# Exponentials of the edge messages placed in a PSUM bank, and query scratch cut from three banks to two

### What is the reference?

```python
# graph attention: N = 6250 nodes, 200000 edges, H = 8 heads, C = 32
xw = (x @ W).reshape(N, H, C)
e = leaky_relu(a_src[src] + a_dst[dst], 0.2)      # per edge and head
ex = exp(e - m[dst])                              # m: maximum per destination
denom = segment_sum(ex, dst)
msg = xw[src] * (ex / (denom[dst] + EPS))[:, :, None]
out = relu(segment_sum(msg, dst) + bias)
# mix, for every query row: a constant, a linear and a quadratic form of the normalized query
y = A * einsum(qn, qn, kv_mod) + scale**2 * Bc * einsum(qn, kv) + scale**4 * Cc * vsum
out = (y[..., 1:] / y[..., :1]) @ Wproj.T + bproj
```

### What does the change do?

ScalarE writes the exponentials twice: first into a new PSUM bank `p_w`, from which DVE's multiply now takes its second operand, then as before into the last eight columns of each message tile, from which TensorE sums the denominators. The wait for a free message buffer moves for the multiply from ScalarE to DVE, and TensorE waits for the second exponential too. The bank comes from the query scratch, which goes from three banks to two; each four pair sums are now issued in two steps of two, and the other query pieces change their steps. The selection is built as before.

```diff
--- before.py
+++ after.py
@@ -64,10 +64,12 @@
 LIST_TILES = T - 2
 SPAN = 4 * OCT
 TQ = (GROUPS_Q + 1) * GT4
-SCR = 3
+SCR = 2
 FR = 8
-PIECES = ("T0 T1 P000 P001 P002 P003 G0 P010 P011 P012 P013 G1 N0 P020 P021 P022 P023 N1 P030 P031 P032 P033 S0 P100 P101 P102 P103 "
+PIECES = ("T0 T1 P000 P001 P002 P003 G0 P010 P011 P012 P013 G1 P020 P021 P022 P023 N0 P030 P031 P032 P033 N1 S0 P100 P101 P102 P103 "
           "P110 P111 P112 P113 P120 P121 P122 P123 P130 P131 P132 P133 S1 O0 O1").split()
+PAIR_STEPS = (((2, 3), (5, 6), (8, 9), (11, 12)), ((15, 16), (17, 18), (19, 20), (21, 22)))
+WEIGH_STEPS = ((4, 7, 10, 13), (17, 19, 21, 23))
 assert STEPS % OCT == 0 and GROUPS_Q * SPAN + OCT < STEPS and OCT % R == 0
 assert LIST_TILES % 2 == 0 and LIST_TILES * LIST_CHUNKS <= E // CHUNK and CHUNKS % (2 * R) == 0 and CHUNKS * CHUNK >= E and CHUNKS == OCT * (T - 1)
 
@@ -840,6 +842,7 @@
             p_m = [ps(f"p_m{i}", [P, 512], c) for i in range(2)]
             p_scr = [ps(f"p_scr{i}", [P, GW], c) for i in range(SCR)]
             p_y = ps("p_y", [P, GW], c)
+            p_w = ps("p_w", [P, 512], c)
             p_sp = [ps(f"p_sp{i}", [P, 512], c) for i in range(2)]
             q_in = sem("q_in", c)
             act_filled = sem("act_filled", c)
@@ -859,6 +862,7 @@
             dst_spread = sem("dst_spread", c)
             logit_ready = sem("logit_ready", c)
             weight_ready = sem("weight_ready", c)
+            denom_ready = sem("denom_ready", c)
             msg_ready = sem("msg_ready", c)
             msg_summed = sem("msg_summed", c)
             acc_added = sem("acc_added", c)
@@ -999,29 +1003,27 @@
                     slot_free(act, n, name)
                     act.activation(feat[slot(name)][:], bank(name)[:], ACT.Square).then_inc(act_freed, 1)
 
-                def square_pairs(n, g, m):
-                    for h in range(HALF):
-                        square(n, f"P{g}{m}{h}")
-
                 def query(n, k):
                     if k in (0, 1):
                         take_queries(n, k)
                         if k == 1:
                             load(n + 1)
-                    elif k in (2, 4, 9, 11):
-                        square_pairs(n, 0, (2, 4, 9, 11).index(k))
-                    elif k in (15, 17, 21, 22):
-                        square_pairs(n, 1, (15, 17, 21, 22).index(k))
-                    elif k in (7, 10):
-                        take_norm(n, (7, 10).index(k))
-                    elif k in (13, 25):
-                        square(n, f"S{(13, 25).index(k)}")
+                    elif k in (10, 13):
+                        take_norm(n, (10, 13).index(k))
+                    elif k in (14, 23):
+                        square(n, f"S{(14, 23).index(k)}")
+                    for g in range(2):
+                        for m in range(FCH):
+                            if k in PAIR_STEPS[g][m]:
+                                for h in range(2):
+                                    square(n, f"P{g}{m}{2 * PAIR_STEPS[g][m].index(k) + h}")
 
                 def body(s, k, n, last):
                     j = k % R
+                    act.wait_ge(logit_ready, s + 1)
+                    act.activation(p_w[:, 0:TC * H].rearrange("p (u h) -> p u h", u=TC), lg[j % 2][:], ACT.Exp).then_inc(weight_ready, 1)
                     wait(act, msg_summed, s - 1)
-                    act.wait_ge(logit_ready, s + 1)
-                    act.activation(msg[j % 2][:, :, D:ROW], lg[j % 2][:], ACT.Exp).then_inc(weight_ready, 1)
+                    act.activation(msg[j % 2][:, :, D:ROW], lg[j % 2][:], ACT.Exp).then_inc(denom_ready, 1)
                     select_turned(s + 3, (k + 3) // R % 2, (j + 3) % R)
                     if j == 1:
                         load_dst(s - 1 + 2 * R, k // R % 2)
@@ -1076,17 +1078,17 @@
                     dve.scalar_tensor_tensor(out=y_t[g][:], in0=p_y[:], scalar=v_col[:, g:g + 1], in1=r_norm[g][:],
                                              op0=ALU.add, op1=ALU.mult).then_inc(y_scaled, 1)
 
-                def query(k, n, last):
-                    if last is not None and (k == 0 or k == 1 and last < GROUPS_Q - 1):
-                        add_mix(last, k)
+                def query(k, n):
                     if n is None:
                         return
-                    if k in (4, 6):
-                        times_gram(n, (4, 6).index(k))
-                    elif k in (8, 11):
-                        invert_norm(n, (8, 11).index(k))
-                    elif k in (17, 28):
-                        scale_y(n, (17, 28).index(k))
+                    if k in (5, 8):
+                        times_gram(n, (5, 8).index(k))
+                    elif k in (11, 14):
+                        invert_norm(n, (11, 14).index(k))
+                    elif k in (16, 25):
+                        scale_y(n, (16, 25).index(k))
+                    elif k == 28 or k == 29 and n < GROUPS_Q - 1:
+                        add_mix(n, k - 28)
 
                 def body(s, k, n, last):
                     j = k % R
@@ -1110,10 +1112,11 @@
                     dve.tensor_tensor(l[:], l[:], pe3[:, :, H:2 * H], ALU.subtract).then_inc(logit_ready, 1)
                     if not (isinstance(s, int) and s < 2):
                         accumulate(s - 2, j - 2, b)
-                    query(k, n, last)
+                    query(k, n)
                     dve.wait_ge(weight_ready, s + 1)
+                    wait(dve, msg_summed, s - 1)
                     m4 = msg[j % 2][:, :, 0:D].rearrange("p u (h e) -> p u h e", h=H)
-                    dve.tensor_tensor(m4, g3[:, :, 0:D].rearrange("p u (h e) -> p u h e", h=H), msg[j % 2][:, :, D:ROW].unsqueeze(3).broadcast_to([P, TC, H, C]), ALU.mult).then_inc(msg_ready, 1)
+                    dve.tensor_tensor(m4, g3[:, :, 0:D].rearrange("p u (h e) -> p u h e", h=H), p_w[:, 0:TC * H].rearrange("p (u h) -> p u h", u=TC).unsqueeze(3).broadcast_to([P, TC, H, C]), ALU.mult).then_inc(msg_ready, 1)
 
                 select(0, 0)
                 rounds(dve, body)
@@ -1140,6 +1143,7 @@
                 def aggregate(s, j):
                     wait(pe, acc_added, s - 1)
                     pe.wait_ge(msg_ready, s + 1)
+                    pe.wait_ge(denom_ready, s + 1)
                     pe.wait_ge(sel_ready, s + 1)
                     for u in range(TC):
                         mm = pe.matmul(p_m[j % 2][:, 0:ROW], sel[j][:, u, :], msg[j % 2][:, u, :], start=(u == 0), stop=(u == TC - 1))
@@ -1153,9 +1157,9 @@
                         mm = pe.transpose(bank(f"T{g}")[:, t * P:(t + 1) * P], qs[:, t, g * P:(g + 1) * P], ident[:])
                     mm.then_inc(act_filled, 1)
 
-                def sum_pairs(n, g, m):
+                def sum_pairs(n, g, m, half):
                     pe.wait_ge(act_freed, act_count(n, f"T{g}"))
-                    for h in range(HALF):
+                    for h in range(2 * half, 2 * half + 2):
                         name = f"P{g}{m}{h}"
                         rows = slice(h * C, (h + 1) * C)
                         bank_free(pe, n, name)
@@ -1199,24 +1203,24 @@
                     mm.then_inc(dve_filled, 1)
 
                 def query(n, k):
-                    pairs = {2: (0, 0), 4: (0, 1), 9: (0, 2), 11: (0, 3), 15: (1, 0), 17: (1, 1), 21: (1, 2), 22: (1, 3)}
-                    sums = {6: (0, 0), 8: (0, 1), 12: (0, 2), 14: (0, 3), 18: (1, 0), 20: (1, 1), 24: (1, 2), 26: (1, 3)}
                     if k in (0, 1):
                         turn_queries(n, k)
-                    elif k in pairs:
-                        sum_pairs(n, *pairs[k])
-                    elif k in sums:
-                        weigh(n, *sums[k])
-                    elif k in (3, 5):
-                        gram(n, (3, 5).index(k))
-                    elif k in (7, 10):
-                        norm(n, (7, 10).index(k))
-                    elif k in (13, 25):
-                        sum_far(n, (13, 25).index(k))
-                    elif k in (16, 27):
-                        weigh_rest(n, (16, 27).index(k))
-                    elif k in (30, 31):
-                        project(n, k - 30)
+                    for g in range(2):
+                        for m in range(FCH):
+                            if k == WEIGH_STEPS[g][m]:
+                                weigh(n, g, m)
+                            if k in PAIR_STEPS[g][m]:
+                                sum_pairs(n, g, m, PAIR_STEPS[g][m].index(k))
+                    if k in (4, 7):
+                        gram(n, (4, 7).index(k))
+                    elif k in (10, 13):
+                        norm(n, (10, 13).index(k))
+                    elif k in (14, 23):
+                        sum_far(n, (14, 23).index(k))
+                    elif k in (15, 24):
+                        weigh_rest(n, (15, 24).index(k))
+                    elif k in (26, 27):
+                        project(n, k - 26)
 
                 def body(s, k, n, last):
```

### What did one profiled run look like?

One profiled execution on the slowest core, in us unless ns is written; L12 is line 12 of the kernel. 1 busy time (PEld: TensorE's weight loads), 2 busy tenths in 40 slices (PEclk: granted clock), 3 DMA queues, 4 the chain that ended last, 5 costly groups with the idle time before them and its releaser, 6 DMA issues. The chain is left out here.

```text
span 3492.6 us, 52008 instructions
## 1 busy us (share of the span) xinstructions
PE 2592.0 (74%) x12153; PEld 1701.5 (49%) x12153; DVE 2383.6 (68%) x5282; ACT 1239.9 (36%) x2631; POOL 2219.9 (64%) x2128
## 2 busy tenths in 40 slices
PE   4888875878887788787778778787853519999930
PEld 2444443445454444445444444445542508888830
DVE  7999996777777777776777767777768813222258
ACT  1333324444444444454444445444431102222210
POOL 2777776777777777777777777777775652222210
PEclk9999997889889888988989988988986559999975
DMA  5111113444454444544444444444441257677743
GB/s 145 29 32 29 32 29 111 130 136 133 136 139 128 139 134 135 140 132 132 132 131 134 131 140 128 137 135 131 135 133 38 76 160 229 233 234 235 234 148 121
DMA packets 305258, 453.64 MB, mean 130 GB/s; under 512 B 117079, under 2 KB 206148, under 8 KB 305017
## 3 DMA queue, kind: packets, MB, share of 16 engines
q0 software_dynamic: 87024, 243.45, 25.3%
q1 hardware_dynamic: 187469, 135.23, 13.4%
q10 hardware_dynamic: 30540, 72.47, 5.9%
HBM read 395.75 MB, written 56.83 MB: 130 GB/s over the span
## 5 line engine op out<-in xcount | busy, mean ns | idle before, releaser
L930 POOL DMA_INDIRECT rows_g<-node_rows,idx x1568 | 1611.5, 1028 | 490.3 <-issue 477.5
L1145 PE MATMUL p_m<-msg,sel 128*128 128x264 f32 x3520 | 1046.6, 448 | 265.5 <-DVE msg L1116 182.5
L1145 PEld LDWEIGHTS p_m<-msg,sel 128*128 128x128 f32 x3520 | 726.7, 217 | 407.1 <-issue 278.7
L1116 DVE TENSOR_TENSOR msg<-rows_g,msg 128x1024 f32<-128x1024 f32 x440 | 536.9, 1220 | 88.7 <-ACT msg L1024 69.3
L1024 ACT ACTIVATE msg<-lg 128x32 f32<-128x32 f32 x440 | 100.3, 228 | 955.1 <-DVE lg L1110 799.1
L1725 POOL DMA_INDIRECT moe<-ysb,token x128 | 123.7, 966 | 375.9 <-DVE ysb L1713 354.5
L1162 PE MATMUL p_scr<-q_t,sel_sum 32*128 32x512 f32 x832 | 264.4, 709 | 115.7 <-ACT qfeat L1000 115.3
L1106 DVE TENSOR_TENSOR lg<-rows_g,ends 128x32 f32<-128x32 f32 x440 | 84.5, 192 | 366.7 <-SPq L951 266.4
L987 ACT ACTIVATE sel_t<-apart,ones 128x512 bf16<-128x512 bf16 x443 | 319.7, 722 | 31.2 <-issue 1.1
L1047 DVE TENSOR_TENSOR sel<-iota_bf,dst_t 128x512 f32<-128x512 bf16 x441 | 304.2, 690 | 24.8 <-issue 6.1
L984 ACT ACTIVATE apart<-dst_all,iota_neg 128x512 bf16<-128x512 bf16 x443 | 313.2, 707 | 8.4 <-DMA dst_all<-dst_bc 8.1
(11 more groups left out here) (310 smaller groups left out, 3330.3 us busy)
## 6 DMA issues: line engine op xcount, KB each, us to landing
dst_all<-dst_bc ACTq DMA_DIRECT2D x112, 512.0 KB, 4.3
wa<-in_L_ffn_w_dram SPq DMA_DIRECT2D x64, 512.0 KB, 3.7
wb<-in_L_ffn_w_dram SPq DMA_DIRECT2D x64, 512.0 KB, 4.7
rows_g<-node_rows,idx POOLq DMA_INDIRECT x1568
xs<-slot_x SPq DMA_DIRECT2D x64, 258.0 KB, 3.5
ya<-moe SPq DMA_DIRECT2D x48, 256.0 KB, 3.0
bb<-in_L_ffn_b_dram SPq DMA_DIRECT2D x64, 128.0 KB, 5.1
qs<-qn_dram ACTq DMA_DIRECT2D x14, 512.0 KB, 6.1
```

The costliest lines, as they stand in the source:

```text
L930: pool.indirect_dma_start(rows_g[:, j, u, :], None, node_rows, bass.IndirectOffsetOnAxis(ap=idx[q][:, j, u:u + 1], axis=0)).then_inc(gathe ...
L1116: dve.tensor_tensor(m4, g3[:, :, 0:D].rearrange("p u (h e) -> p u h e", h=H), msg[j % 2][:, :, D:ROW].unsqueeze(3).broadcast_to([P, TC, H, ...
L1145: mm = pe.matmul(p_m[j % 2][:, 0:ROW], sel[j][:, u, :], msg[j % 2][:, u, :], start=(u == 0), stop=(u == TC - 1))
```

### How fast was the old version?

| what | value |
|---|---|
| measured, median of 3 | 3487.39 us |
| profiled execution: its own time | 3494.41 us |
| profiled execution: span | 3492.6 us |
| PE busy | 2592.0 us (74%) |
| DVE busy | 2383.6 us (68%) |
| ACT busy | 1239.9 us (36%) |
| POOL busy | 2219.9 us (64%) |
| DMA, mean over the span | 130 GB/s |

### What did the forecast say?

The prediction took GpSimd's back-to-back gathers to bound the edge stage. From 3487 us it took off 127 us of gather excess and added 40 us given back, for 3400 us, range 3350 to 3460.

### Faster or slower?

Faster: a run takes 2.3% less time than it did.

The kernel with the change takes 3411.35 us (median of 8 runs, 3408.01 to 3415.16) against 3490.98 us before (median of 8 runs, 3483.02 to 3502.56): ratio 0.977, 95% interval 0.9752 to 0.9788. The profiled spans are 3407.2 and 3492.6 us, 85.4 us apart. The first gather of the edge stage starts at 550.8 us, as before (550.4), and the last at 2554.3 instead of 2638.5 us. The stage is 84.6 us shorter by these two marks, all but 0.8 us of the difference of the spans; other stages gave next to nothing.

What follows compares the result with a forecast made beforehand.

Steps and rivals of the forecast that it cites:

- GpSimd sets the pace: Edge stage, 550 to 2,640 us: 1,568 gathers issued back to back, idle only 0.30 us of issue each, 475.7 us in all.
- What the change can reach, 127 us: Edge-stage gathers: excess of mean over undisturbed time, 1568 x (1.028 - 0.947) = 127 us, laid to the message multiply.
- What is given back, 40 us: Edge-stage gathers falling into DVE's selection instead: 0.12 us a step, some 50 us in 440 steps, 20 to 60 by phases.
- The way to the slower side: Edge stage: two-bank scratch and added waits make PE and DVE the pace, 4.9 us a step, near 3550 us; slower 0.05.
- The sum: Whole kernel: 3487 - 127 + 40 = 3400 us, range 3350 to 3460; faster by over 0.5% given 0.88.

### Why was the prediction right?

**The main cause of the outcome.** GpSimd, which issues 1,568 gathers back to back, sets the time of the edge stage. A gather that started while DVE read two operands from SBUF was held, and ended only 0.82 us behind DVE's operation. With the exponentials in PSUM the message multiply no longer holds any: 295 gathers that started inside it took 1.331 us in the mean before, 403 took 0.948 us after. The mean of all went from 1.028 to 0.974 us, and 1568 x 0.054 = 85 us agrees with the 85.4 us by which the profiled span shrank. With that operand put back into SBUF (and the multiply waiting for the exponentials there), all else as changed, the kernel took 3511.5 us against 3495.3 us of before, with gathers of 1.045 us, so the whole gain hangs on where that operand lies.

The Trainium skill, page "SBUF — State Buffer", section "Who interferes with whom", says that a DVE instruction with two SBUF inputs contends with a GpSimd instruction that reads SBUF, and one with at most one SBUF input (outside certain fast modes) does not. This case's traces agree for a gather by indirect DMA: 295 gathers that started inside the multiply took 1.331 us with both inputs in SBUF, 403 took 0.948 us with one in PSUM. The same section infers that such a two-input operation does not stall the making of DMA descriptors; for this gather, whose row numbers lie in SBUF, the measured holds decide against carrying that over.

**GpSimd sets the pace.** The prediction read this from 475.7 us of idle time that was all issue, 0.30 us before each gather, and from DVE's 264 us of waiting for gathered rows. It held: the stage shrank by 84.6 us while the gathers' busy time shrank by 84.8 us and the gaps between them stayed at 478 us. With the scratch of two banks and the new query steps alone, TensorE's stalls before pair sums fell from 115.7 to 7.3 us and the kernel took 3499.1 against 3495.3 us, no gain.

**What the change can reach, 127 us.** The prediction multiplied the gap between mean and median gather, 0.081 us, by 1,568. It took that excess for the multiply's work, and concluded that a DVE operation that reads twice from SBUF holds a gather from one gather that was held and one that was not: thin ground for a rule that proved right. Sorted by what DVE was doing, the gathers of before confirm it: those that started inside the multiply carry 113.4 us, inside the selection 10.3 us, inside the addition of a bias of the mix 3.9 us, and none that started inside the accumulation or the reciprocal carry any. The multiply's own share was thus 113, not 127 us; the other 14 us lay where this change does not reach. The next term was too large as well, by 10 us.

**What is given back, 40 us.** The prediction expected gathers to fall into the selection instead, some 50 us for evenly spread starts and 20 to 60 by phase. Measured: 1568 x (0.974 - 0.947) = 42 us are left, 39.9 of them in 151 gathers that start inside the selection, where 24 with 10.3 us did before. Only 30 us are thus new, not 40. With the multiply's 113 us that makes a gain of 83 us, against 127 - 40 = 87 in the prediction: one term was 14 us too large and the other 10 us, and that the two nearly cancel is luck. The number of starts rose because a held gather used to end 0.82 us behind the multiply, when the selection (0.69 us) that follows at once was over. In the changed kernel the gather before had started inside a multiply in 128 of the 151 cases, where it is no longer held. With one operand of the selection in PSUM too, nearly all of the 42 us went: gathers of 0.948 us and 3371.7 us, a ratio of 0.9645 to before where the change alone has 0.977.

**The way to the slower side was not taken.** Fewer scratch banks, TensorE's wait for a second exponential and DVE's wait for the message buffer were to make DVE and TensorE the pace, at 4.9 us a step, a figure for which the prediction gave no working. A step took 4.55 us (2003.5 / 440). DVE's waiting for gathered rows is the measure of that slack, and it stayed: 264.9 us after against 266.4 us before. The new steps helped little in the time. With the operand in PSUM but the old steps and two banks the kernel took 3417.8 us (0.9775 against 0.977). The slack fell to 97.3 us and was used up in places: nine gathers waited 10.2 us beyond their usual gaps, seven of them for DVE's messages. So the wait that the prediction feared exists with the old steps, at a cost of about 10 us; the new ones keep it away.

**The sum** came to 3400 us against 3411.35 measured, from 3490.98 of before. The gain of 87 us was 80 by the medians and 85 by the two profiled executions.

**What stays open.** Which part of a gather is held (the reading of its row numbers from SBUF, or another) no run shows. The kernel with only the operand put back is 12 us slower than the kernel with only the schedule changed, though both multiply from SBUF. Its gathers show where: 355 against 312 started inside a multiply, 1.045 against 1.029 us in the mean, though its trace is of its slowest execution and exaggerates the difference (23 us by the spans). That two exponentials ahead of the multiply shift its phase against the gathers is an argument; no run isolates it.

### What carries over to other kernels?

When the pace-setter is a row of equal instructions, compare its mean with its median: the gap times the count is what something else takes from it, and sorting its starts by what the other engines were doing names the thief. Idle-time columns do not show such a hold, since it counts as busy time. If GpSimd issues gathers and sets the pace, give each long DVE operation that reads twice from SBUF one operand in PSUM; the multiply (1.22 us) and the selection (0.69 us) became no slower by it. Removing holds from one operation moves starts into the next one, so count the give-back before claiming the whole gap.

### What did the runs show of the hardware that was not expected?

The hold acts at the start of a gather only. The gather at 1541.75 us of the changed kernel started 0.10 us behind the start of a selection and was held for 0.45 us, while one that is already under way when such an operation begins goes on undisturbed: in the kernel before, 370 gathers met no such operation at their start and had a multiply begin later in their own time, and they took 0.946 us in the mean, 0.967 at most.

The other way round a gather holds DVE, but only for a moment. The multiply's mean hides it (1.220 us before, 1.215 after). In the changed kernel, 560 to 2560 us, two small operations on tiles of the same size differ in their means, and a pair of rows shows why:

```profile
L1112 DVE TENSOR_TENSOR lg<-lg,ends 128x32 f32<-128x32 f32 x439 | 90.4, 206 | 35.0 <-issue 3.0
...
L1110 DVE SCALAR_TENSOR_TENSOR lg<-lg 128x32 f32<-128x32 f32 x439 | 84.9, 193 | 35.5 <-issue 3.4
...
1512.31 0.26 DVE L1112 TENSOR_TENSOR lg<-lg,ends 128x32 f32<-128x32 f32 x1
1512.35 0.95 POOL L934 DMA_INDIRECT rows_g<-node_rows,idx  x1 [0.30 <-issue]
```

The DVE operation began 0.04 us before the gather and took 0.26 us, while the gather took its usual 0.95. Of its 440 runs 94 were longer than the usual 0.193 us, by up to 0.076 us and 5.7 us in all, each begun between 0.04 us before and 0.02 us after the start of a gather. Operations with both inputs in SBUF show this, up to the multiply of the kernel before (nine of 440, by up to 0.07 us); the multiply with one operand in PSUM and the accumulation never do (0.002 us at most). Here it costs nothing, since DVE has slack.

A held gather ends 0.81 to 0.82 us behind the operation that holds it, 0.13 us less than its own 0.947 us. In the changed kernel this fits all 142 gathers that took over 0.98 us, but for the first of the stage (1.19 us), beside which DVE does nothing.
